# A graph-network kernel on Trainium2: another order of the work in layer 0, and bucket counts on all partitions

## The chip, the cores and the metric

The program runs on one core of a Trainium2 chip. The metric is the device time of one execution in microseconds (us), as the median of several executions. The engines are TensorE (PE in the rows, PEld its weight loads), VectorE (DVE), ScalarE (ACT), GpSimd (POOL) and SyncE (SP, which here only issues loads).

## The reference, cut to what matters

Two graph layers run over 3125 nodes and 53125 edges that are sorted by `dst`. Layer 0 averages the source nodes' rows per `src` and layer 1 is an attention over the edges of each `dst`:

```
agg = segment_sum(x[dst], src)             # layer 0: row = src, col = dst
agg = agg / (deg + 1e-6)
x1  = layernorm(x + relu(concat(x, agg) @ W + b))
loop_attr = segment_sum(edge_attr, dst) / cnt   # layer 1
...                                             # attention over the edges of each dst
out = layernorm(x1 + layer1(x1, edge_attr))
```

The change lies in the function `layer0`. It makes two sums: `src_sum`, the rows of `x` that are gathered by `dst` and summed by `src`, and `attr_sum`, the edge attributes summed by `dst`. The edges come sorted by `dst`, so `attr_sum` can be made at once; for `src_sum` the kernel first has to sort the edges by `src` into 25 buckets of 128 nodes.

## The kernel before

`program` calls `layer0`, `nodes`, `attend` and `finish` one after the other; only `layer0` and its `Plan` are touched. The edges lie in 425 tiles of 125. `Plan` cuts the tiles into five parts (45, 86, 98, 98 and 98 tiles) and sorts each part by itself. For a part p these tasks follow one another:

- **rank**: `mark_buckets` (L594, VectorE) marks in bf16 which bucket each edge of a chunk belongs to; `count_chunk` (L878, TensorE) multiplies the marks by a column of ones and so gets the counts as one row; `scan_chunk` (L609, VectorE) turns the row into running starts, `base_row`; `sum_chunk` multiplies the marks by a triangular matrix, which ranks an edge inside its tile (L888), and adds `base_row` on all partitions by a second product of one row of ones (L889, fp32); `place_chunk` (L618, VectorE) reduces that to each edge's place. A part has three chunks (part 0) or five.
- **perm**: the places are turned into products that permute the edges. For a group of four tiles `make_high` (L644, VectorE) and `make_low` (L496 and L503, ScalarE; in the groups that `by_vector` names L651 and L655 on VectorE) make two one-hot matrices, and `permute` (L906, TensorE) multiplies them. Three buffers (`LB`) hold `low` and `high`. `decode` (L661 to L668, VectorE) reads the result and gives the rows' numbers to GpSimd.
- **gathers**: GpSimd fetches 128 rows of `x` with each indirect DMA (L469), four to a block, 104 blocks in all, into a ring of 16 blocks (`RING_G`). It waits for the part's `decode` and for the ring.
- **count, turn, loc**: small tasks that tell which gathered rows belong to which bucket.
- **pair** (134 of them): `make_onehot_s` (L726, VectorE), `sum_src` (L134 clears a PSUM bank, L985 are four products, TensorE) and `add_src` (L719, VectorE), which adds the bank `ps_g` to `src_sum`. The next `sum_src` waits for that addition, since there is one bank.
- **attr** (113 of them): `make_onehot` (L480 and L485, ScalarE, three buffers `OB`), `sum_attr` (L134 and L969, TensorE, bank `ps_a`) and `add_attr` (L713, VectorE). SyncE loads the attributes into four buffers.
- **tiles, upto, pick, nodes, slots** prepare the edge slots of layer 1 and the numbers that attr needs: five comparisons (L821) and five more (L826) on VectorE, a product over all of them (L1054) and two sets of products `by_slot` (L959, L960) on TensorE.

The order is written by hand: `Plan.steps` makes a list of 109 steps of tasks, and every engine walks that list and issues its own share of each task, in order. In a step all pairs come first, then the attrs, then rank or perm tasks. Before the list starts, part 0 is ranked and permuted by straight code. In the list, VectorE's share of `pair` q is the one-hot of q + 1 and then the addition of q - 1; of `attr` j it is the addition of j - 1; of `perm` i it is `high` of group i + 2. ScalarE's share of `attr` j is the one-hot of j + 2, of `perm` i `low` of group i + 2.

## Time and profile before

| what | us |
|---|---|
| median of 3 runs (1578.56 to 1580.57) | 1579.27 |
| the profiled execution | 1578.68 |
| its span, first to last instruction | 1576.9 |
| layer 0 in it, up to its last addition | 819.4 |
| TensorE busy in the span | 1181.5 (75%) |
| VectorE busy | 1030.9 (65%) |
| ScalarE busy | 946.2 (60%) |
| GpSimd busy | 901.9 (57%) |

No engine is busy all the time. The kernel has stages with different limits, so shares over the whole span say little; layer 0 is read by stretches between the `decode` tasks of its five parts, and in each stretch by what the engines wait for. The granted clock of TensorE (PEclk) has two levels in the rows, 0.5 and 1, which are 1.2 and 2.4 GHz; a mean between them tells how long each held. For the first 154 us no event of the clock is on record, and the rows print 1.00 there.

### The profile page before, as it was taken

The numbers are of one execution on the slowest core, as the hardware profiler recorded it, in microseconds if no ns is written. First come the engines' busy times: TensorE is split into PE (matmuls) and PEld (weight loads), VectorE is DVE, ScalarE is ACT, GpSimd is POOL, SyncE is SP. The second block draws the span as 40 slices with busy tenths as digits, with TensorE's granted clock in tenths as the row PEclk, the third lists the DMA queues.
The fourth block names the chain that finished last, engine by engine and source line by source line (L and its number), as shares of the span: only waits on it lengthen the run. The fifth ranks groups of instructions, "written<-read, shape, count | busy, mean of one in ns | idle before, by whom it ended". The sixth has DMA issues, their size and how long they took to land. (4 is left out here: it accounts for less than half of the span.)

```text
span 1576.9 us, 30126 instructions
## 1 busy us (share of the span) xinstructions
PE 1181.5 (75%) x8100; PEld 1031.9 (65%) x8113; DVE 1030.9 (65%) x2073; ACT 946.2 (60%) x2641; POOL 901.9 (57%) x896
## 2 busy tenths in 40 slices
PE   7587677677766777676669878887878888888860
PEld 6285566556654776566556678787778777777750
DVE  5644444555445553545556568898898888888866
ACT  5174477437974698645514586566666666666515
POOL 0845374575637564755100576777777777777504
PEclk9999688869887897998999989999999999998975
DMA  2120121222312232434311233333333333333101
GB/s 60 41 60 28 39 72 52 66 71 80 99 55 79 68 101 76 131 109 113 89 33 42 59 111 91 95 100 100 96 102 99 102 95 100 100 103 95 43 0 41
DMA packets 154727, 122.13 MB, mean 77 GB/s; under 512 B 19931, under 2 KB 139960, under 8 KB 154568
## 3 DMA queue, kind: packets, MB, share of 16 engines
q1 hardware_dynamic: 126888, 63.47, 14.0%
q0 software_dynamic: 27680, 56.74, 13.1%
q8 instruction: 75, 1.23, 0.3%
q14 instruction: 84, 0.69, 0.1%
HBM read 116.90 MB, written 3.24 MB: 76 GB/s over the span
## 5 line engine op out<-in xcount | busy, mean ns | idle before, releaser
L469 POOL DMA_INDIRECT gathered<-in_x,row_idx x416 | 422.6, 1016 | 333.4 <-issue 118.3
L1402 POOL DMA_INDIRECT xl<-xl_rows,src_idx x429 | 437.7, 1020 | 142.9 <-issue 128.9
L503 ACT ACTIVATE low<-apart_l,value,minus_value 125x128 f32<-125x128 f32 x373 | 153.9, 482 | 59.2 <-PE ps_v L906 56.6
L1680 PE MATMUL ps_cs<-w_e,attr_t 128*125 128x128 f32 x904 | 184.8, 288 | 0.0
L1681 PE MATMUL ps_cs<-src_sum,onehot_ct 128*125 x904 | 184.5, 288 | 0.0
L985 PE MATMUL ps_g<-gathered,onehot_s 128*128 x1056 | 181.1, 327 | 0.0
L985 PEld LDWEIGHTS ps_g<-gathered,onehot_s 128*128 128x128 f32 x1056 | 166.8, 239 | 6.9 <-issue 0.6
L496 ACT ACTIVATE apart_l<-column,low_f 125x128 f32<-125x128 f32 x373 | 118.8, 388 | 73.3 <-DVEq L634 67.4
L906 PE MATMUL ps_v<-high,low 125*128 125x96 f32 (+2 forms) x850 | 140.2, 333 | 27.9 <-ACT low L503 25.9
L906 PEld LDWEIGHTS ps_v<-high,low 125*128 125x128 f32 x850 | 134.8, 247 | 31.8 <-ACT low L503 28.6
L485 ACT ACTIVATE onehot<-apart 125x512 f32<-125x512 f32 x113 | 71.2, 630 | 136.4 <-PE ps_a L969 134.5
L134 PE MATMUL ps_g<-zeros 128*128 128x258 bf16 x264 | 59.8, 315 | 123.5 <-DVE src_sum L719 113.8
L719 DVE TENSOR_TENSOR src_sum<-src_sum,ps_g 128x516 f32 x132 | 90.9, 689 | 87.9 <-PE ps_g L985 78.4
L480 ACT ACTIVATE apart<-column,dst_lo 125x128 f32<-125x128 f32 x452 | 143.7, 389 | 6.1 <-ACT onehot L485 0.4
L1415 ACT ACTIVATE apart<-column,dst_lo 125x128 f32<-125x128 f32 x452 | 144.2, 395 | 5.3 <-PEq L1107 5.2
L1680 PEld LDWEIGHTS ps_cs<-w_e,attr_t 128*125 128x125 f32 x904 | 146.6, 203 | 0.0
L1681 PEld LDWEIGHTS ps_cs<-src_sum,onehot_ct 128*125 128x125 f32 x904 | 145.9, 203 | 0.0
L1426 ACT COPY attr_t<-ps_ce 128x500 f32<-128x500 f32 x113 | 65.0, 575 | 126.6 <-PE ps_ce L1642 126.6
L713 DVE TENSOR_TENSOR attr_sum<-attr_sum,ps_a 128x516 f32 x113 | 77.8, 689 | 96.4 <-PE ps_a L969 95.8
L644 DVE SCALAR_TENSOR_TENSOR high<-iota_k,high_f 125x384 f32<-125x384 f32 (+3 forms) x109 | 55.5, 514 | 122.8 <-PE ps_v L906 121.8
L969 PE MATMUL ps_a<-attr,onehot 125*128 125x129 f32 x904 | 135.7, 298 | 0.0
L1707 PE MATMUL ps_m<-message,onehot_c 125*128 125x136 f32 x904 | 130.3, 288 | 0.0
(316 smaller groups left out, 2310.0 us busy)
## 6 DMA issues: line engine op xcount, KB each, us to landing
attr<-in_ea SPq DMA_DIRECT2D x452, 62.5 KB
attr_c<-in_ea SPq DMA_DIRECT2D x452, 62.5 KB
xl<-xl_rows,src_idx POOLq DMA_INDIRECT x449, 3.0
gathered<-in_x,row_idx POOLq DMA_INDIRECT x416, 2.8
xl_rows<-x_nodes SPq DMA_DIRECT2D x5, 320.0 KB, 2.5
out<-x SPq DMA_DIRECT2D x4, 320.0 KB
out<-x SPq DMA_DIRECT2D x1, 256.0 KB
src_i<-in_src SPq DMA_DIRECT2D x1, 207.5 KB
```

What stands on the lines that cost most here:

```text
L469: pool.indirect_dma_start(out=rows[:, k % (RING_G * U), 0:P], out_offset=None, in_=a["x"], in_offset=bass.IndirectOffsetOnAxis(ap=row_idx[ ...
L480: act.activation(apart[:, u, :], m.column[0:TE, :], ACT.Abs, bias=m.dst_lo[0:TE, j * U + u:j * U + u + 1], scale=-1.0).then_inc(apart_read ...
L496: act.activation(apart_l[:, u, :], m.column[0:TE, :], ACT.Abs, bias=low_f[:, p % 2, t:t + 1], scale=-1.0).then_inc(apart_l_ready, 1)
L503: act.activation(low[n % LB][:, u, :], apart_l[:, u, :], ACT.Relu, bias=value[:, t:t + 1], scale=minus_value[:, t:t + 1]).then_inc(low_rea ...
L906: mm = pe.matmul(ps_v[:, 0:T2], low[n % LB][:, u, :], high[n % LB][:, u, 0:T2], start=(t == 0), stop=(t == plan.sizes[p] - 1), skip_group_ ...
L969: mm = pe.matmul(ps_a[:, bass.ds(places[u], 1), 0:P + 1], onehot[j % OB][:, u, :], attr[j % AB][:, u, :], start=False, stop=(u == U - 1), ...
L985: mm = pe.matmul(bank[:, bass.ds(numbers_of[u], 1), 0:P + 1], onehot_s[q % LB][:, u, :], rows[:, bass.ds(numbers_of[U + u], 1), :], start= ...
L1402: pool.indirect_dma_start(out=xl[off % RING][:, u, :], out_offset=None, in_=m.xl_rows, in_offset=bass.IndirectOffsetOnAxis(ap=m.src_idx[:, ...
L1415: act.activation(apart[:, u, :], m.column[0:TE, :], ACT.Abs, bias=m.dst_lo[0:TE, bass.ds(j * U + u, 1)], scale=-1.0).then_inc(apart_ready, 1)
L1680: pe.matmul(out, attr_t[off % 2][:, u, :], m.w_e[:], start=True, stop=False)
L1681: mm = pe.matmul(out, onehot_t[off % 2][:, u, :], m.src_sum[:, bass.ds(numbers_of["node", off][u], 1), 0:P], start=False, stop=True)
L1707: mm = pe.matmul(ps_m[:, bass.ds(numbers_of["window", w][u], 1), 0:W], onehot[w % RING][:, u, :], message[w % 2][:, u, :], start=False, st ...
```

## The change

`Plan.steps` writes another list, of 110 steps. Inside a step, pairs, attrs, ranks and perms are now spread among one another by a sort key. Pairs start at step 8 instead of 12 and attrs at 17 instead of 12, with other rates. The preparation of the slots moves from steps 0 to 6, in part 1, to steps 11 to 15, among the ranks of part 2. VectorE adds a finished pair or attr at its next task, whatever that is (`add_last`), no longer at the next pair or attr. `by_vector` names 35 groups (6, 8, 7, 7 and 7 of the five parts) instead of 13 (6, 7, 0, 0, 0). `OB` goes from 3 to 4. The banks `ps_v` and `ps_c` become one tensor `ps_w`, and after the last part is sorted every second attr uses it in place of `ps_a`. In the ranks the counts are made on 125 partitions, scanned there (`base_all`), and VectorE adds the base to the ranks before the reduction; the fp32 product L889 is gone, and `sum_chunk` no longer waits for the scan.

```diff
     def by_vector(self, n):
         p, i = self.groups[n]
-        return p == 0 and i % 2 == 0 or p == 1 and i % 3 == 2
+        return i % (2, 3, 4, 4, 4)[p] == 0
...
-        prep = {0: "tiles", 1: "upto", 2: "pick", 4: "nodes", 5: "slots", 6: "numbers"}
+        prep = {11: "tiles", 12: "upto", 13: "pick", 14: "nodes", 15: "slots", 86: "edges", 87: "firsts", 89: "ends 0",
...
-        for j in range(len(plan)):
-            if j >= 12:
-                for _ in range(2):
-                    if pairs <= self.Q and (pairs == self.Q or self.last_gather(pairs) + 2 <= j):
-                        put(j, "pair", pairs)
...
+            pairs_due += 1.45 if j >= 8 else 0.0
...
+            put("pair", some, 0.1)
+            attr_due += 0.0 if j < 17 else 1.15 if j < 75 else 1.6
...
+            put("attr", some, 0.5)
...
+                put("rank", [(p, k) for k in spread(n + 3, rank_at[p], rank_to[p], j)], 0.7)
...
+                put("perm", [(p, k - 2) for k in spread(groups + 2, perm_at[p], perm_to[p], j)], 0.3)
...
+            plan.append([tuple(t[1:]) for t in sorted(items, key=lambda t: t[0])])
...
-    AB, OB, LB = 4, 3, 3
+    AB, OB, LB = 4, 4, 3
...
+        def attr_bank(j):
+
+            return ps_w if j > late and (j - late) % 2 else ps_a
...
-                dve.tensor_tensor_scan(base_row[:, 1 + cols.start:1 + cols.stop], bank[0:1, 0:width],
-                                       m.zeros[0:1, 0:width], base_row[:, cols.start:cols.start + 1], ALU.add,
+                dve.tensor_tensor_scan(base_all[:, 1 + cols.start:1 + cols.stop], bank[0:TE, 0:width],
+                                       m.zeros[0:TE, 0:width], base_all[:, cols.start:cols.start + 1], ALU.add,
...
-                dve.tensor_reduce(place_c[:, c, 0:n], bank[0:TE, 0:width].rearrange("e (b t) -> e t b", t=n), AX.X,
+                link(dve.tensor_tensor(summed_c[:, 0:width], base_all[:, cols], bank[0:TE, 0:width], ALU.add))
+                dve.tensor_reduce(place_c[:, c, 0:n], summed_c[:, 0:width].rearrange("e (b t) -> e t b", t=n), AX.X,
...
+            def add_last(task, k):
...
+                    add_src(k, bases2.pop(k))
...
+                    add_attr(k, bases.pop(k))
...
+                    add_last(*last)
+                    last = (task, which[0]) if task in ("pair", "attr") else (None, 0)
                     if task == "pair":
                         q = which[0]
-                        for k in ((0, 1) if q == 0 else (q + 1,)):
+                        for k in ((0, 1, 2) if q == 0 else (q + 2,)):
...
-                pe.matmul(bank[0:1, 0:width], ones_half[0:TE, 0:1], in_bucket[:, cols], start=True, stop=True).then_inc(
+                pe.matmul(bank[0:TE, 0:width], ones_half[0:TE, 0:TE], in_bucket[:, cols], start=True, stop=True).then_inc(
...
-                pe.wait_ge(scanned, plan.chunk0[p] + c + 1)
-                pe.matmul(bank[0:TE, 0:width], rank[:], in_bucket[:, cols], start=True, stop=False)
-                pe.matmul(bank[0:TE, 0:width], m.ones_row[0:1, 0:TE], base_row[:, cols], start=False, stop=True).then_inc(
+                pe.wait_ge(in_bucket_ready, plan.chunk0[p] + c + 1)
+                pe.matmul(bank[0:TE, 0:width], rank[:], in_bucket[:, cols], start=True, stop=True).then_inc(
```

The list's effect shows in the instructions' order. First TensorE at the end of part 1's ranks and the start of its perms (L888 and L889 are ranks, L926 the starts, L1054 the preparation's sum, L906 perms, L959 and L960 the slots), before:

```order
L888 MATMUL ps_c<-in_bucket,rank 125x430
L889 MATMUL ps_c<-x,ones_row 125x430
L926 MATMUL ps_t<-ones_row,x 25x1
L1054 MATMUL ps_a<-src_sum,ones 128x456 x5
L906 MATMUL ps_v<-high,low 128x84 x4
L960 MATMUL ps_g<-pick,dst_f 125x85
L959 MATMUL ps_g<-pick,dst_f 125x85
```

and in the changed kernel (L912 ranks, L957, L965 and L974 part 0's count, turn and loc, L949 the starts, L929 perms):

```order
L957 MATMUL ps_t<-begun_b,ones 128x68
L912 MATMUL ps_w<-in_bucket,rank 125x430
L902 MATMUL ps_p<-in_bucket,ones_half 125x430
L912 MATMUL ps_w<-in_bucket,rank 125x430 x2
L965 MATMUL ps_t<-ident,src_f 44x128
L949 MATMUL ps_t<-ones_row,x 25x1
L929 MATMUL ps_w<-high,low 128x84 x4
L974 MATMUL ps_t<-pick,src_t 128x68
```

The preparation's products no longer stand ahead of the first perms of part 1, and the ranks lost their second product.

Then VectorE in the perms of part 3 (L726 is the one-hot of a pair, L719 and L713 are the additions of a pair and of an attr, L644 is `high`), before:

```order
L644 SCALAR_TENSOR_TENSOR high<-iota_k,high_f 125x384
L726 SCALAR_TENSOR_TENSOR onehot_s<-column,loc 128x512
L719 ISA
L719 TENSOR_TENSOR src_sum<-src_sum,ps_g 128x516
L713 ISA
L713 TENSOR_TENSOR attr_sum<-attr_sum,ps_a 128x516
L644 SCALAR_TENSOR_TENSOR high<-iota_k,high_f 125x384 x2
```

and in the changed kernel (L744, L737, L731 and L662 in the same roles; L669 and L673 are `low` and the values of a group that VectorE now makes):

```order
L744 SCALAR_TENSOR_TENSOR onehot_s<-column,loc 128x512
L737 ISA
L737 TENSOR_TENSOR src_sum<-src_sum,ps_g 128x516
L662 SCALAR_TENSOR_TENSOR high<-iota_k,high_f 125x384
L669 SCALAR_TENSOR_TENSOR low<-column,low_f 125x512
L673 TENSOR_TENSOR high<-high,value 125x384
L731 ISA
L731 TENSOR_TENSOR attr_sum<-attr_sum,ps_a 128x516
```

The addition of a pair stands right behind that pair's own one-hot task, ahead of the next `high`, and not behind the next pair's one-hot.

Last, VectorE behind the last part's sort, before:

```order
L719 ISA
L719 TENSOR_TENSOR src_sum<-src_sum,ps_g 128x516
L713 ISA
L713 TENSOR_TENSOR attr_sum<-attr_sum,ps_a 128x516
L713 ISA
L713 TENSOR_TENSOR attr_sum<-attr_sum,ps_a 128x516
L726 SCALAR_TENSOR_TENSOR onehot_s<-column,loc 128x512
```

and in the changed kernel:

```order
L737 ISA
L737 TENSOR_TENSOR src_sum<-src_sum,ps_g 128x516
L731 ISA
L731 TENSOR_TENSOR attr_sum<-attr_sum,ps_a 128x516
L731 ISA
L731 TENSOR_TENSOR attr_sum<-attr_sum,ps_w 128x516
L744 SCALAR_TENSOR_TENSOR onehot_s<-column,loc 128x512
```

Two attrs that follow each other no longer share a bank.

## Rows read from the trace of the kernel before

**Rows 1.** Windows, cut at the five decodes: us, busy by engine, PEclk, DMA, GB/s
```profile
0.00:38.30 38.30, 29.82 (x112) 23.90 (x112) 19.71 (x51) 20.01 (x44) 2.96 (x21) 1.00 0.24 62
38.30:132.20 93.90, 69.76 (x248) 53.71 (x249) 45.92 (x111) 45.67 (x118) 51.76 (x44) 1.00 0.15 42
132.20:293.50 161.30, 115.75 (x665) 96.82 (x664) 79.02 (x148) 96.70 (x267) 86.69 (x84) 0.80 0.18 51
293.50:456.90 163.40, 118.62 (x753) 101.38 (x753) 81.82 (x146) 112.76 (x315) 96.43 (x96) 0.81 0.27 77
456.90:615.90 159.00, 116.32 (x753) 100.85 (x753) 81.61 (x146) 113.33 (x316) 95.33 (x96) 0.83 0.28 79
615.90:819.40 203.50, 136.75 (x1027) 121.12 (x1027) 101.71 (x173) 100.97 (x265) 92.43 (x96) 0.93 0.35 97
```

**Rows 2.** Windows of part 3: its perms, then its ranks
```profile
343.00:457.00 114.00, 86.03 (x616) 79.68 (x614) 54.04 (x96) 100.18 (x281) 58.59 (x60) 0.87 0.27 77
...
301.20:343.00 41.80, 27.44 (x96) 16.99 (x97) 23.37 (x40) 9.77 (x26) 32.35 (x32) 0.62 0.27 76
```

**Rows 3.** Waits in layer 0: engine, line, waited for: us in total, times, longest
```profile
PE ps_g L134 <- DVE src_sum L719: 113.8, 75, 5.7
PE ps_a L134 <- DVE attr_sum L713: 26.9, 27, 1.3
...
DVE attr_sum L713 <- PE ps_a L969: 95.8, 58, 4.5
DVE src_sum L719 <- PE ps_g L985: 78.4, 52, 5.0
...
ACT onehot L485 <- PE ps_a L969: 134.5, 53, 12.1
...
POOL gathered L469 <- issue: 118.3, 388, 0.3
...
POOL gathered L469 <- PE ps_g L985: 99.5, 23, 20.3
```

**Rows 4.** Timeline, one round trip: start, us, instruction, idle before it
```profile
254.71 0.69 DVE L719 TENSOR_TENSOR src_sum<-src_sum,ps_g 128x516 f32 x1 [1.00 <-PE ps_g L985]
...
255.77 0.38 PE L134 MATMUL ps_g<-zeros 128*128 128x258 bf16 x2 [1.20 <-DVE src_sum L719]
```

**Rows 5.** Groups of layer 0 by line and form: busy us, mean ns, idle before
```profile
L503 ACT ACTIVATE low<-apart_l,value,minus_value 125x128 f32<-125x128 f32 x373 | 153.9, 482 | 59.2 <-PE ps_v L906 56.6
L480 ACT ACTIVATE apart<-column,dst_lo 125x128 f32<-125x128 f32 x452 | 143.7, 389 | 6.1 <-ACT onehot L485 0.4
L496 ACT ACTIVATE apart_l<-column,low_f 125x128 f32<-125x128 f32 x373 | 118.8, 388 | 73.3 <-DVEq L634 67.4 <-ACT low L503 0.4
...
L485 ACT ACTIVATE onehot<-apart 125x512 f32<-125x512 f32 x113 | 71.2, 630 | 136.4 <-PE ps_a L969 134.5
...
L889 PE MATMUL ps_c<-x,ones_row 1*125 1x490 f32 x30 | 23.8, 883 | 0.0
...
L609 DVE TENSOR_TENSOR_SCAN x<-ps_p,x,zeros 1x490 f32<-1x490 f32 x15 | 18.4, 1224 | 23.2 <-PE ps_p L878 23.1
...
L618 DVE TENSOR_REDUCE place_c<-ps_c 125x98 f32<-125x490 f32 x15 | 9.7, 648 | 14.2 <-PE ps_c L889 14.2
...
L651 DVE SCALAR_TENSOR_TENSOR low<-column,low_f 125x512 f32<-125x512 f32 x13 | 8.9, 685 | 0.0
```

**Rows 6.** Timeline of part 1 and its preparation, columns as in rows 4
```profile
68.53 8.04 POOL L469 DMA_INDIRECT gathered<-in_x,row_idx  x1 [0.30 <-issue]
...
70.51 7.97 PE L1054 MATMUL ps_a<-src_sum,ones 85*128 85x456 f32 x10 [5.32 <-DVE src_sum L821]
...
78.27 1.84 PE L906 MATMUL ps_v<-high,low 125*128 125x84 f32 x8
...
87.52 15.56 PE L906 MATMUL ps_v<-high,low 125*128 125x84 f32 x72
```

**Rows 7.** One line, the gathers: duration ns min/median/max, first and last start us
```profile
L469 POOL DMA_INDIRECT gathered<-in_x,row_idx x416: 938/944/8042, 39.1 to 758.7; - x139
```

More of the change, by code:

```diff
@@ L281, in steps @@
+            j += 1
         return plan
@@ L406, in layer0 @@
         EARLIEST, PRESET = 6, 13
+        order = [task for tasks in steps for task in tasks]
+        late = min(k[1] for k in order[order.index(("loc", NP - 1)):] if k[0] == "attr") + 1
+        def attr_bank(j):
+            return ps_w if j > late and (j - late) % 2 else ps_a
         def sum_bank(q):
```

151 lines of the change are left out of this document (77 added, 74 removed).

## The prediction

> **What bounds the kernel now.** The end of layer 0 is what the change can move, so the first view is the windows cut at the five decodes [rows 1]. The reader is to see that no engine fills a stretch. From the second decode on TensorE is busy 116 to 119 us of some 160 in each part, ScalarE 97 to 113, VectorE about 80, GpSimd 87 to 96; behind the last decode TensorE is busy 137 of 203.5. So layer 0 is bound by in-order engines that wait for each other, not by one of them. Part 3 in two halves shows two limits [rows 2]: in its perms ScalarE is busy 100.2 of 114.0 us (88%), in its ranks TensorE only 27.4 of 41.8, at a granted clock of 0.62.
>
> The second view is what they wait for [rows 3]. TensorE loses 113.8 us in 75 waits before it clears `ps_g` again, because the addition of the pair before is not done, and 26.9 us on `ps_a` in the same way. VectorE in turn waits 78.4 and 95.8 us for the sums that it is to add, and ScalarE 134.5 us for a free one-hot buffer. One round trip can be read in the timeline [rows 4]: the addition starts 1.00 us after VectorE went idle, takes 0.69, and TensorE stood idle 1.20 us before the next clear. GpSimd is the floor: a gather takes 0.944 us [rows 7] and 118.3 / 388 = 0.305 us pass before the next [rows 3], so 1.25 us each, 520 us for 416, and 24 blocks of four, one part, 120 us.
>
> **The change, stretch by stretch.** I take TensorE's busy time of each stretch, change it by what comes and goes, and estimate its idle time, all against the profiled execution's 1578.7 us, 0.6 us under the median. The length of the five decodes' stretches and of the tail is that of layer 0; what comes behind it is the same code and is costed at nothing.
>
> Prices first. Behind the last decode the old list holds 97 pairs and attrs, so one costs TensorE at most 136.75 / 97 = 1.4 us at a clock of 0.93 [rows 1], some 1.5 in the parts and 2.5 at the lower level, and VectorE 0.69 for the addition [rows 4]. The dropped product L889 cost 2 x 0.883 = 1.77 us a chunk [rows 5], 8 to 9 us a part, all of it on the ranks' path since the reduction waits for it. In its place VectorE adds: nearest row the reduction of the same 490 columns, 0.65 us. The scan on 125 partitions is not in the trace: on one it takes 1.22 us [rows 5]. Its lower end is that, its upper end that plus another 0.65; I take the lower, because the reduction's 125 partitions of 490 columns take less than the scan's one, and keep 0.65 x 20 chunks = 13 us for the range. A gain is excluded, as it has the same columns. A group that goes from ScalarE to VectorE takes 4 x (153.9 + 118.8) / 373 = 2.9 us off ScalarE and gives VectorE 0.685 and a multiplication, taken as another 0.685 [rows 5]; seven groups are 20 us and 10 us a part. VectorE, at half of its time [rows 1], has room.
>
> Part 0: three chunks lose a product; two of them are covered by the scans. 1 us less.
>
> Part 1: the preparation leaves. TensorE started the sum L1054 at 70.51, and the first perm came at 78.27; the slots' products fill the time from 80.1 to 87.52 [rows 6]. So 7.8 and 7.4 us go, and 1.2 of L1054's wait. The ranks' five chunks give 5 x (1.77 - 0.65) = 5.6, of which the small tasks of part 0, now among them, take back about 3.5. Pairs 0 and 1 come in, 5 us at the low clock. Sum: 13.5 us less, 80.4. By then the perms run at the pace of ScalarE and TensorE as before.
>
> Part 2: L1054 and the slots arrive, +15 us of TensorE. Between the two decodes the new list has 41 pairs and attrs and the old one 44, -5, and the ranks lose 9: 117 us busy. Idle is 161.3 - 115.8 = 45.5. The round trips inside the perms go, since another task stands between a pair and the next; the ranks keep theirs (count, scan, count), so I take 34. 151, 10 less.
>
> Part 3, counted in the lists likewise: 59 pairs and attrs in place of 53, +9, ranks -8: 119.6 busy. Idle 44.8 becomes 29: about 11 us of round trips and some 5 of waits for ScalarE's `low` go, since ScalarE's work falls from 113 by 20 and rises by 6 for three attrs. What is late next is TensorE itself, at 80%, and in the ranks VectorE. 148.5, 15 less. Part 4: 55 in place of 53, +3, ranks -8: 111 busy, idle 42.7 to 31: 142, 17 less.
>
> Behind the last decode: 90 pairs and attrs in place of 97, -9: 128 busy. The waits for `attr_sum`, nearly all here, end with the second bank. Idle 66.8 could fall to 20, and that would be 148. GpSimd sets a floor beside it: the last part's 96 gathers kept it busy 92.4 us [rows 1], and 96 x 0.305 = 29 pass between them, 122; then the last pair fetched and six others, seven of 1.4 us and two round trips of 1.2, 12: 134 and the landing of the last gather. I take 150, 53.5 less.
>
> The sum is 1 + 13.5 + 10 + 15 + 17 + 53.5 = 110 us: 1578.7 - 110 = 1469. The moved tasks pass three queues. SyncE's attribute loads now wait for the `nodes` task of step 14 instead of 4, but attrs start at step 17 instead of 12; four buffers stand as before. GpSimd gets its rows' numbers earlier with each decode and waits less for the ring. VectorE's additions now stand ahead of the next `high`: if TensorE is late with a sum, that `high` is late too, but it is made two groups ahead.
>
> **The rivals.** *The clock follows.* The granted clock was 0.62 in ranks, 0.87 in perms and 0.93 in the tail [rows 1, 2]. If less idle time lifts parts 2 to 4 from 0.81 to the tail's 0.93, their 117 us of busy time are 102: 15 less in each, 45 in all, 1424; GpSimd's 120 us a part would still fit. Against it: the ranks stay full of short waits. The Trainium skill, "TensorE: Matmul & The Clock Gate", Part 1, says that the low clock is the default and activity lifts it; by that rule this rival is the likeliest and the time would be 1424. The trace agrees in direction, 0.62 beside 66% busy and 0.87 beside 75% [rows 2], and disagrees in that the tail has the highest clock at 67% busy [rows 1].
>
> *The waits change their name.* TensorE waits as long for VectorE in the ranks, for ScalarE or for gathers, and of parts 2 to 4 nothing is won. Then 1 + 13.5 from the first two stretches, 26.9 of `attr_sum` waits and 9 of units remain: 50, 1529. For it: ScalarE waits 134.5 us for TensorE and TensorE for it, which is what coupled engines look like. That the list doesn't spread what it says it spreads would end here too.
>
> *VectorE in lockstep, slower.* Each of 247 additions now blocks VectorE until the sum just issued is done. VectorE's 410 us of layer 0 become 410 + 22 x 1.37 + 23 x 0.65 = 455; the waits are 1.51 and 1.65 us in the mean now [rows 3], and if all 247 have them, 390 us, layer 0 lasts 845, 26 more: 1605. It decides from a mean wait of (819.4 - 455) / 247 = 1.48 us. Against it: a sum takes TensorE 1.4 us or less at the upper clock, as above, and VectorE has a one-hot or a `high` to make meanwhile.
>
> **How the numbers follow.** Forecast 1469 (1440 to 1500): 0.55. Clock follows, 1424: 0.20. Waits change their name, 1529: 0.17. No change within 0.2% (about what a measurement of this kernel can tell): 0.03. Lockstep, 1605: 0.05. The range takes in the first three with the scan's 13 us and the spread of each: 1415 to 1540; outside lie the lockstep, no change, and the outer part of the clock's and the waits' cases, together under 0.2. Faster 0.92, same 0.03, slower 0.05.
>
> **What would show it.** The decodes should come near 37, 118, 269, 417 and 559 us and the last addition near 709. No L1054 should stand ahead of part 1's perms. TensorE's waits for `src_sum` should fall from 113.8 to under 60 us, those for `attr_sum` to a few; ScalarE's busy time in layer 0 by some 60; a scan should take 1.2 us on 125 partitions. Gathers should end within 15 us of layer 0's end, where 60 lie between now [rows 1, 7]. The forecast is wrong if TensorE's idle time in parts 2 to 4 stays above 40 us each (waits renamed), if it is under 20 or the clock over 0.9 (clock follows), or if VectorE's waits for sums grow past 300 us (lockstep).

## The result, and the profile after

The changed kernel takes 1471.97 us (median of 4 runs, 1468.09 to 1476.85) beside 1578.91 (1577.58 to 1580.57) of the kernel before on the same chip: a ratio of 0.9324 (95% interval 0.9294 to 0.9354). The forecast was 1469. The profiled execution took 1472.82 us, 1.8 us more than its span of 1471.0. The total came out within 3 us, but not for the reasons given, so that the closeness is luck: inside the 107 us stands a gain of 98 in one kind of stretch and a loss of 53 in another, and the forecast had neither size.

First the windows, cut at the five decodes as in [rows 1]. Columns: window, us, busy time of PE, PEld, DVE, ACT and POOL, granted clock, DMA share, GB/s.

```profile
0.00:39.30 39.30, 24.19 (x106) 22.86 (x106) 22.41 (x55) 20.01 (x44) 3.07 (x21) 1.00 0.24 60
39.30:112.90 73.60, 47.72 (x218) 41.67 (x219) 46.65 (x104) 41.21 (x113) 45.04 (x44) 1.00 0.14 40
112.90:263.20 150.30, 102.78 (x668) 88.91 (x667) 94.94 (x178) 84.16 (x226) 83.84 (x84) 0.77 0.23 66
263.20:407.70 144.50, 108.41 (x806) 97.27 (x804) 99.24 (x173) 98.78 (x274) 97.73 (x96) 0.87 0.33 91
407.70:551.20 143.50, 106.30 (x773) 96.01 (x771) 94.68 (x166) 99.56 (x277) 95.75 (x96) 0.86 0.33 92
551.20:713.10 161.90, 120.78 (x948) 108.46 (x947) 95.74 (x162) 88.26 (x232) 94.84 (x96) 0.95 0.41 110
```

From decode to decode (the cuts here lie up to 0.4 us later in the decode than those of [rows 1]) parts 1 to 4 are 20.0, 11.0, 18.9 and 15.4 us shorter, the tail 41.7, and part 0 is 0.6 longer. TensorE is busy 77 us less (510.2 in all; 587.0 is the sum of [rows 1]), but it still stands idle 47.5, 36.1 and 37.2 us in parts 2 to 4 and 41.1 in the tail.

A part has two stages, and they went opposite ways. Windows of part 3 before, then after: first the ranks (from the decode of part 2 to the reduction into `place_f`), then the perms (from there to the decode).

```profile
293.50:338.80 45.30, 31.86 (x135) 21.01 (x135) 24.25 (x39) 9.78 (x27) 34.74 (x33) 0.70 0.27 77
338.80:456.90 118.10, 86.76 (x618) 80.37 (x618) 57.57 (x108) 102.99 (x288) 61.69 (x63) 0.86 0.27 77
```

```profile
263.10:319.00 55.90, 34.12 (x187) 28.35 (x188) 34.96 (x51) 13.52 (x36) 42.49 (x43) 0.67 0.30 85
319.00:407.60 88.60, 74.29 (x619) 68.91 (x618) 64.28 (x123) 85.17 (x237) 55.24 (x54) 0.99 0.34 96
```

The perms lost 29.5 us, with ScalarE busy 96% of what is left. The ranks became 10.6 us longer. They hold 16 additions of pairs and attrs where there were 11; TensorE, with 2.3 us more work, now idles 21.8 us there in place of 13.4. The same cut through all traces gives the table on which the rest is built (us of the profiled execution; ranks and perms summed over parts 2 to 4; the edit of each kernel is told below):

| kernel | ratio to before (95%) | end of part 1 | ranks 2-4 | perms 2-4 | tail | end of layer 0 |
|---|---|---|---|---|---|---|
| before | 1 | 132.2 | 122.4 | 361.3 | 203.5 | 819.4 |
| changed | 0.9324 (0.9294-0.9354) | 112.8 | 175.6 | 262.8 | 161.8 | 713.0 |
| old_ranks | 0.9383 (0.9356-0.9410) | 117.9 | 183.7 | 264.3 | 162.2 | 728.0 |
| old_vector | 0.9715 (0.9693-0.9737) | 114.9 | 177.7 | 321.3 | 161.3 | 775.3 |
| old_list | 0.9430 (0.9404-0.9456) | 114.2 | 161.8 | 295.7 | 162.3 | 734.0 |
| old_prep | 0.9323 (0.9281-0.9365) | 132.6 | 159.6 | 263.6 | 161.2 | 716.9 |
| one_attr_bank | 0.9369 (0.9326-0.9412) | 112.6 | 175.6 | 262.7 | 168.7 | 719.6 |
| late_add | 0.9061 (0.9018-0.9105) | 114.1 | 121.8 | 273.8 | 162.1 | 671.7 |
| past_ranks | 0.9019 (0.8978-0.9061) | 112.4 | 127.9 | 264.6 | 161.1 | 666.0 |
| two_banks | 0.9042 (0.9005-0.9079) | 105.4 | 139.9 | 262.6 | 161.8 | 669.6 |
| fewer_gathers | 0.9026 (0.8979-0.9072) | 107.4 | 140.3 | 263.1 | 161.6 | 672.4 |
| fast1 | 0.8902 (0.8842-0.8962) | 110.2 | 122.9 | 281.5 | 141.3 | 655.9 |
| fast2 | 0.8947 (0.8905-0.8988) | 104.9 | 147.2 | 264.7 | 138.9 | 655.7 |
| fast3 | 0.8804 (0.8764-0.8844) | 109.0 | 119.7 | 265.0 | 141.1 | 634.8 |

The change is -19.4 (end of part 1), +53.2 (ranks), -98.5 (perms), -41.7 (tail): -106.4, which is the whole result. A little work also moved between the stages: of the pairs and attrs that are added in parts 2 to 4, 38 now fall into the ranks and 117 into the perms, where it was 23 and 125.

The waits in layer 0, columns as in [rows 3]:

```profile
DVE src_sum L737 <- PE ps_g L1010: 102.1, 70, 9.7
DVE attr_sum L731 <- PE ps_a L996: 80.9, 72, 3.6
...
ACT onehot L499 <- PE ps_a L996: 58.0, 14, 14.0
PE ps_w L912 <- DVE place_c L636: 55.5, 16, 4.7
...
PE ps_g L134 <- DVE src_sum L737: 34.8, 28, 4.3
...
DVE attr_sum L731 <- PE ps_w L996: 19.2, 18, 3.5
...
PE ps_a L134 <- DVE attr_sum L731: 2.2, 2, 1.3
```

Against [rows 3], TensorE's wait for `src_sum` fell from 113.8 to 34.8 us and the one for `attr_sum` from 26.9 to 2.2, ScalarE's for a free one-hot from 134.5 to 58.0 and 16.4. VectorE's own waits for sums rose from 174 to 202 us. And one line stands high that was low before: TensorE waits 55.5 us, 16 times, for `place_c`, the reduction of the chunk before, at the sum of a rank chunk. Before it was:

```profile
PE ps_c L888 <- DVE place_c L618: 19.9, 10, 2.5
```

What VectorE does for a chunk, by form (busy us, mean ns, idle before), answering to L609 and L618 of [rows 5]:

```profile
L623 DVE TENSOR_TENSOR_SCAN x<-ps_p,x,zeros 125x490 f32<-125x490 f32 x15 | 18.5, 1233 | 0.1
L636 DVE TENSOR_REDUCE place_c<-x 125x98 f32<-125x490 f32 x15 | 15.5, 1035 | 0.5
...
L635 DVE TENSOR_TENSOR x<-x,ps_w 125x490 f32<-125x490 f32 x15 | 9.8, 650 | 0.0
```

The scan on 125 partitions takes what it took on one, and the new addition the 0.65 us that the forecast gave it. The reduction, which now reads the sum from SBUF, went from 0.648 to 1.035 us. The trace of before had a row that prices this: the reduction into `place_f`, of the same size and stride, reads SBUF there too, and takes 1.033.

```profile
L627 DVE TENSOR_REDUCE place_f<-place_c 125x98 f32<-125x490 f32 x3 | 3.1, 1033 | 0.1
```

One cycle of part 3's ranks shows how the two engines stand (timeline: start, us, instruction, idle before and its releaser). VectorE first, then TensorE:

```profile
290.06 1.03 DVE L636 TENSOR_REDUCE place_c<-x 125x98 f32<-125x490 f32 x1
291.01 0.68 DVE L744 SCALAR_TENSOR_TENSOR onehot_s<-column,loc 128x512 f32<-128x512 f32 x1
294.52 0.69 DVE L737 TENSOR_TENSOR src_sum<-src_sum,ps_g 128x516 f32 x1 [2.83 <-PE ps_g L1010]
295.13 1.23 DVE L623 TENSOR_TENSOR_SCAN x<-ps_p,x,zeros 125x490 f32<-125x490 f32 x1
296.28 0.64 DVE L635 TENSOR_TENSOR x<-x,ps_w 125x490 f32<-125x490 f32 x1
296.96 1.03 DVE L636 TENSOR_REDUCE place_c<-x 125x98 f32<-125x490 f32 x1
301.63 0.69 DVE L731 TENSOR_TENSOR attr_sum<-attr_sum,ps_a 128x516 f32 x1 [3.64 <-PE ps_a L996]
```

```profile
291.15 0.67 PE L912 MATMUL ps_w<-in_bucket,rank 125*125 125x490 bf16 x1 [4.29 <-DVE place_c L636]
291.61 0.61 PE L902 MATMUL ps_p<-in_bucket,ones_half 125*125 125x490 bf16 x1
292.02 0.64 PE L134 MATMUL ps_g<-zeros 128*128 128x258 bf16 x2
292.45 1.92 PE L1010 MATMUL ps_g<-gathered,onehot_s 128*128 x8
298.05 0.67 PE L912 MATMUL ps_w<-in_bucket,rank 125*125 125x490 bf16 x1 [3.67 <-DVE place_c L636]
```

TensorE waits at the chunk's sum until VectorE has reduced the chunk before (291.1). Then it does that sum, a count and a pair, at the low clock; VectorE has nothing to do but to wait for that pair, 2.83 us, because its addition now stands first. Only then come the scan, the base and the reduction, while TensorE stands idle 3.67 us. The two hardly ever work at once, and the chunk takes 6.9 us (from 291.15 to 298.05). Such a ring, in which each of two engines waits for what the other makes only after its own wait, is called the loop below.

### The profile page after: what moved, and what is told of

The parts are those of the page before. It is cut to its first block and busy times, and to the rows that moved or that the text cites. A ratio compares the mean times of both kernels' runs of the same rounds, so it can differ in the third digit from the quotient of the medians.

```text
span 1471.0 us, 29934 instructions
## 1 busy us (share of the span) xinstructions
PE 1106.2 (75%) x8067; PEld 988.3 (67%) x8067; DVE 1074.9 (73%) x2140; ACT 888.7 (60%) x2481; POOL 896.0 (61%) x896
## 5 line engine op out<-in xcount | busy, mean ns | idle before, releaser
L737 DVE TENSOR_TENSOR src_sum<-src_sum,ps_g 128x516 f32 x132 | 91.1, 690 | 109.3 <-PE ps_g L1010 102.1
L1010 PE MATMUL ps_g<-gathered,onehot_s 128*128 x1056 | 162.4, 303 | 0.2 <-DVE onehot_s L744 0.2
L929 PE MATMUL ps_w<-high,low 125*128 125x96 f32 (+2 forms) x850 | 136.5, 321 | 33.5 <-ACT low L517 21.7
L929 PEld LDWEIGHTS ps_w<-high,low 125*128 125x128 f32 x850 | 128.5, 235 | 39.0 <-ACT low L517 26.5
L1010 PEld LDWEIGHTS ps_g<-gathered,onehot_s 128*128 128x128 f32 x1056 | 149.0, 217 | 6.3 <-issue 1.1
L510 ACT ACTIVATE apart_l<-column,low_f 125x128 f32<-125x128 f32 x293 | 93.1, 388 | 68.7 <-DVEq L652 64.8
L731 DVE TENSOR_TENSOR attr_sum<-attr_sum,ps_a 128x516 f32 x92 | 63.7, 692 | 83.7 <-PE ps_a L996 80.9
L517 ACT ACTIVATE low<-apart_l,value,minus_value 125x128 f32<-125x128 f32 x293 | 120.8, 482 | 6.5 <-PE ps_w L929 4.2
L1731 PEld LDWEIGHTS ps_m<-message,onehot_c 125*128 125x128 f32 x904 | 115.6, 193 | 5.5
L1666 PE MATMUL ps_ce<-ident,attr_c 125*128 125x125 f32 x452 | 73.2, 287 | 54.6 <-issue 46.7
L996 PE MATMUL ps_a<-attr,onehot 125*128 125x129 f32 x736 | 104.1, 287 | 0.0
```

The costliest lines, as they stand in the source:

```text
L510: act.activation(apart_l[:, u, :], m.column[0:TE, :], ACT.Abs, bias=low_f[:, p % 2, t:t + 1], scale=-1.0).then_inc(apart_l_ready, 1)
L517: act.activation(low[n % LB][:, u, :], apart_l[:, u, :], ACT.Relu, bias=value[:, t:t + 1], scale=minus_value[:, t:t + 1]).then_inc(low_rea ...
L929: mm = pe.matmul(ps_v[:, 0:T2], low[n % LB][:, u, :], high[n % LB][:, u, 0:T2], start=(t == 0), stop=(t == plan.sizes[p] - 1), skip_group_ ...
L996: mm = pe.matmul(bank[:, bass.ds(places[u], 1), 0:P + 1], onehot[j % OB][:, u, :], attr[j % AB][:, u, :], start=False, stop=(u == U - 1), ...
L1010: mm = pe.matmul(bank[:, bass.ds(numbers_of[u], 1), 0:P + 1], onehot_s[q % LB][:, u, :], rows[:, bass.ds(numbers_of[U + u], 1), :], start= ...
L1731: mm = pe.matmul(ps_m[:, bass.ds(numbers_of["window", w][u], 1), 0:W], onehot[w % RING][:, u, :], message[w % 2][:, u, :], start=False, st ...
```

## Experiments: what the ranks lost

Of the runs below, unless told otherwise, each is the changed kernel with one edit, timed in 3 rounds beside the kernel before.

**The additions everywhere one step later** (`late_add`): VectorE adds at the next pair or attr, not at the next task of any kind.

```
-                    add_last(*last)
-                    last = (task, which[0]) if task in ("pair", "attr") else (None, 0)
+                    if task in ("pair", "attr"):
+                        add_last(*last)
+                        last = (task, which[0])
```

> The changed kernel, in which VectorE adds a pair's or an attr's sum only at the next pair or attr, as before, not at the next task of any kind; the list is as changed. Theory, the place of the addition is half of what breaks the round trips: TensorE's next clear waits 1.2 us or more again where a perm lay between, in some 130 of 247 cases: 1472 + 0.7 x 130 = 1563 at most, 1500 likely. Rival, an addition that comes later finds its sum finished, so that VectorE waits less (218 us for sums in the changed kernel) and its high come earlier: 1465 to 1475.

The ratio is 0.9061, some 41 us faster than the change. The theory on record, that the early addition is half of what breaks the round trips and the late one costs some 28 us, is wrong; the rival (1465 to 1475) had the reason right and was far too mild. VectorE's waits for `src_sum` fell from 102.1 to 55.4 us. The table says where: the ranks fell from 175.6 to 121.8 us, the perms rose by 11.

**Only past the ranks** (`past_ranks`): the same, for ranks alone.

```
-                    add_last(*last)
-                    last = (task, which[0]) if task in ("pair", "attr") else (None, 0)
+                    if task != "rank":
+                        add_last(*last)
+                        last = (task, which[0]) if task in ("pair", "attr") else (None, 0)
```

> The changed kernel (1472 us) with one edit: where the task behind a pair or an attr is a rank's, VectorE does the rank's scan, marks and reduction first and adds the sum at the next task that is no rank. Among perms and in the tail the additions stay where the change put them. Theory, the 39 us that the late additions won everywhere lie in the ranks, where a VectorE that waits for a sum holds the place_c that TensorE waits for ahead of that sum: part 3's ranks go from 50 us to 40 as there, the same 10 in parts 2 and 4, and 1430 to 1440 in all. Rival, they lie among the perms, where a waiting VectorE holds up high: 1460 to 1472. In between, half in each: 1450.

The ratio is 0.9019, 48 us faster, and all of it lies in the ranks (175.6 to 127.9); the perms keep their time. Windows of part 3's ranks and perms in this kernel, columns as above:

```profile
248.10:288.90 40.80, 26.56 (x180) 22.12 (x181) 34.35 (x51) 13.52 (x36) 31.06 (x31) 0.90 0.32 94
288.90:379.20 90.30, 80.45 (x636) 75.88 (x636) 64.41 (x122) 86.69 (x241) 68.32 (x66) 0.93 0.37 104
```

And VectorE's timeline in the same place as above:

```profile
273.16 0.64 DVE L635 TENSOR_TENSOR x<-x,ps_w 125x490 f32<-125x490 f32 x1
273.84 1.03 DVE L636 TENSOR_REDUCE place_c<-x 125x98 f32<-125x490 f32 x1
274.79 0.68 DVE L737 TENSOR_TENSOR src_sum<-src_sum,ps_g 128x516 f32 x1
275.66 1.24 DVE L623 TENSOR_TENSOR_SCAN x<-ps_p,x,zeros 125x490 f32<-125x490 f32 x1 [0.19 <-PE ps_p L903]
276.81 0.64 DVE L635 TENSOR_TENSOR x<-x,ps_w 125x490 f32<-125x490 f32 x1
```

VectorE is busy 34.35 of 40.80 us here, as much work as before the edit (34.96) in 15 us less: the chunk shown takes 3.65 us from reduction to reduction, and the addition finds its sum done. TensorE's clock rose from 0.67 to 0.90, so that its busy time fell by 7.6 of those 15 us. The clock rose together with the shorter waits; how much of the gain would be there without it no run separates.

**The other end of the same cycle** (`two_banks`): the additions stay, but the sum of a chunk no longer waits for the reduction of the chunk before, and the base is added in place, so that the reduction reads PSUM.

```
-                bank = SUM_BANKS[c] if p == 0 else ps_c
+                bank = SUM_BANKS[c] if p == 0 else (ps_c, ps_v)[c % 2]
...
-                    pe.wait_ge(chunk_placed, plan.chunk0[p] + c)
+                    pe.wait_ge(chunk_placed, plan.chunk0[p] + max(c - 1, 0))
+                    pe.wait_ge(decoded, p)
...
-                link(dve.tensor_tensor(summed_c[:, 0:width], base_all[:, cols], bank[0:TE, 0:width], ALU.add))
-                dve.tensor_reduce(place_c[:, c, 0:n], summed_c[:, 0:width].rearrange("e (b t) -> e t b", t=n), AX.X,
+                link(dve.tensor_tensor(bank[0:TE, 0:width], base_all[:, cols], bank[0:TE, 0:width], ALU.add))
+                dve.tensor_reduce(place_c[:, c, 0:n], bank[0:TE, 0:width].rearrange("e (b t) -> e t b", t=n), AX.X,
...
```

> The changed kernel with VectorE's addition of the base written back into the bank, so that the reduction reads PSUM (forecast 0.64 us in place of the 1.035 from SBUF), and with the sums of a part's chunks alternately in ps_c and ps_v, so that a sum waits for the reduction two chunks back. Theory, TensorE's 55.5 us of waits for place_c are what the ranks lost in place of the product: 8 us from the reduction and 20 to 35 from the waits, 1430 to 1445. Rival: the wait moves on to the scan that the next count needs, or to the additions that hold VectorE, and only the reduction's 8 us are won: 1464. Rival: nothing, 1472.

The ratio is 0.9042, 45 us faster, as the first theory had it: 36 of them in the ranks of parts 2 to 4, 7 in part 1. The reduction by form in layer 0 of this kernel, then two of its waits:

```profile
L633 DVE TENSOR_REDUCE place_c<-ps_w 125x98 f32<-125x490 f32 x15 | 10.0, 668 | 0.5
```

```profile
PE ps_p L899 <- DVE x L622: 27.5, 16, 2.2
...
PE ps_w L910 <- DVE place_c L633: 7.7, 9, 2.7
```

TensorE's wait for `place_c` went from 55.5 to 7.7 us; a good quarter of it, 13.6 us, moved on to the scan that the next count needs (13.9 to 27.5). The reduction alone, 0.37 us shorter in each of 20 chunks, is worth an estimated 7 us. So the cycle can be cut at either end, and either cut wins much the same in all, 48 or 45 us: it was one loop of two waits. In the ranks of parts 2 to 4 alone the later addition wins 48 and the second bank 36.

**The old ranks** (`old_ranks`): counts on one partition, the base joined by the float32 product, the reduction from PSUM; all else as changed.

```
...
-                pe.wait_ge(in_bucket_ready, plan.chunk0[p] + c + 1)
-                pe.matmul(bank[0:TE, 0:width], rank[:], in_bucket[:, cols], start=True, stop=True).then_inc(
+                pe.wait_ge(scanned, plan.chunk0[p] + c + 1)
+                pe.matmul(bank[0:TE, 0:width], rank[:], in_bucket[:, cols], start=True, stop=False)
+                pe.matmul(bank[0:TE, 0:width], m.ones_row[0:1, 0:TE], base_row[:, cols], start=False, stop=True).then_inc(
                     chunk_summed, 1)
...
```

> The changed kernel (1472 us, layer 0 ends at 713) with the ranks of before: counts on one partition, scanned there, the base joined by the float32 product with the row of ones, the reduction straight from PSUM. List, VectorE groups, second bank and preparation stay as changed. Forecast's theory: the dropped product is 1.77 us a chunk on the ranks' path and comes back 20 times, 35 us, while VectorE loses the addition (0.65 a chunk) and the longer reduction (1.035 in place of 0.64), 21 us: 14 us more, 1486. Rival 1, TensorE's work in the ranks is hidden behind other waits: 1472 or less, because VectorE becomes 21 us lighter. Rival 2, the product also drags the granted clock: more than 35, over 1507.

The ratio is 0.9383, 9 us slower than the change where the forecast's theory had 14; neither rival holds. In the profiled execution layer 0 is 15.0 us longer, 8 in the ranks of parts 2 to 4 and 5 in part 1. TensorE is busy 567.4 us in place of 510.2, 44 of these 57 us with the float32 product: 57 us of busy time came back for 15 us of time, and the wait for `place_c` fell from 55.5 us to 36.8.

```profile
PE ps_w L908 <- DVE place_c L632: 36.8, 16, 3.2
```

So the new ranks are a gain, but a small one. The longer reduction and the second step lie on VectorE, the engine for which the ranks wait.

## Experiments: what the perms won

**The old choice of VectorE's groups** (`old_vector`):

```
-        return i % (2, 3, 4, 4, 4)[p] == 0
+        return p == 0 and i % 2 == 0 or p == 1 and i % 3 == 2
```

> The changed kernel with the old choice of the groups whose one-hots VectorE makes (none in parts 2 to 4). ScalarE gets 7 groups x 2.9 = 20 us more in each of parts 2 to 4. Theory that ScalarE bounds the perms (85.3 of 87.7 us in part 3's, 97%): each of these parts grows by 15 to 20, 1520 in all. Rival, that the perms are bound by the round trips between TensorE and VectorE and ScalarE's load follows: TensorE waits only some 12 us for low in part 3, and the time grows by under 10: 1480.

The ratio is 0.9715: 62 us slower, more than the theory that ScalarE bounds the perms had given, and more than half of the whole gain. The perms are 58.5 us longer. The 21 groups that went back to ScalarE hold 78 tiles, and its busy time for `low` grew by 58.7 us (213.9 to 272.6) for 80, 0.73 a tile: 57 us for the 78. Part 3's perms:

```profile
342.90:450.80 107.90, 80.34 (x609) 73.10 (x609) 57.24 (x108) 104.50 (x292) 52.09 (x54) 0.94 0.28 79
```

ScalarE is busy 97% of it, at a granted TensorE clock of 0.94 and with TensorE idle 27.6 us. So with the new order inside a step the perms last as long as ScalarE's work, and what goes to it lengthens them one for one.

**The old order inside a step** (`old_list`): each step's pairs, then its attrs, then all else; no task changes its step.

```
-            plan.append([tuple(t[1:]) for t in sorted(items, key=lambda t: t[0])])
+            plan.append([tuple(t[1:]) for t in sorted(items, key=lambda t: ("pair", "attr").index(t[1]) if t[1] in ("pair", "attr") else 2)])
```

> The changed kernel with each step's tasks sorted as before: its pairs, then its attrs, then everything else; which task is in which step doesn't change. Forecast's theory: the round trips of 2.9 us return inside the perms, some 11 us in each of parts 2 to 4, and a few in the tail: 1472 + 38 = 1510. Rival, the clock follows: with the idle time the granted clock of the perms falls from 1.00 to the 0.87 of before as well, and TensorE's 73 us a part get 10 longer: 1540. Rival, the order inside a step is worth nothing since each engine has queued work: 1472 to 1480.

The ratio is 0.9430, 17 us slower. The order is worth 33 us in the perms (295.7 beside 262.8) and gives 14 of it back in the ranks; the tail doesn't care (162.3 beside 161.8). By parts the perms are 15.9, 5.1 and 11.9 us longer and the ranks 10.0, 0.6 and 3.3 shorter. Part 2's two numbers are in part one shift: the slots' products run from 163.4 to 171.2 in the changed kernel, ahead of the end of its ranks at 176.9, but from 165.6 to 176.5 in this one, mostly behind it (168.3). Over whole parts the order is worth 5.9, 4.6 and 8.6 us. The loop in the ranks is there with either order: TensorE waits 12.8 us for `place_c` in part 3's ranks with the old one and 14.2 with the new. The rival with the clock fell: part 3's perms have 0.94 in place of 0.99, and 5 us more.

## Experiments: part 1 and the tail

**The preparation where it was** (`old_prep`):

```
-        prep = {11: "tiles", 12: "upto", 13: "pick", 14: "nodes", 15: "slots", 86: "edges", 87: "firsts", 89: "ends 0",
+        prep = {0: "tiles", 1: "upto", 2: "pick", 4: "nodes", 5: "slots", 86: "edges", 87: "firsts", 89: "ends 0",
```

> The changed kernel with the preparation (tiles, upto, pick, nodes, slots) back in steps 0 to 5, ahead of and among part 1's perms. Forecast's theory: it costs part 1 16 us and gives part 2 back TensorE's 15 us of sums and products, of which the rest of part 2 had hidden some 5: part 1 ends 16 later, part 2 is 10 to 15 shorter, in all 1473 to 1478. Rival: in part 2 the preparation is dearer than in part 1, because ScalarE stands 38 us behind the wait for pick, in order, with the next low and one-hots behind it: then the old place is the better one, 1460 or less. Rival on the other side: the preparation is hidden in part 2, and the whole 16 are lost: 1488.

The ratio is 0.9323, the change's own 0.9324. Part 1 is 19.8 us longer and the ranks of part 2 16.2 shorter. The move is worth 20 us in part 1, and part 2 pays nearly all of it back, though TensorE is busy only 37 of the 64 us of its ranks: idle time in a chain of waits took up nothing of a step that was put into the same queues. VectorE's timeline in part 2 of the changed kernel shows two long waits there:

```profile
140.83 0.69 DVE L737 TENSOR_TENSOR src_sum<-src_sum,ps_g 128x516 f32 x1 [9.72 <-PE ps_g L1010]
...
173.48 0.69 DVE L737 TENSOR_TENSOR src_sum<-src_sum,ps_g 128x516 f32 x1 [8.01 <-PE ps_g L1010]
```

In both cases the pair stands behind the preparation on TensorE (the sum L1078 from 130.6 to 138.5, the slots' products to 171.2), and VectorE, which adds it first, does nothing else meanwhile. That is in part the early addition again: in `past_ranks` the two waits behind the preparation are 6.3 and 3.8 us. No run has the old place together with the later addition, so whether the move pays without the loop is open. The forecast's theory had the time nearly right (1473 to 1478; measured 1475.88).

**One bank for the attrs of the tail** (`one_attr_bank`):

```
-            return ps_w if j > late and (j - late) % 2 else ps_a
+            return ps_a
...
-                pe.wait_ge(attr_added, j + 1 if j <= late else j)
+                pe.wait_ge(attr_added, j + 1)
```

> The changed kernel without the second bank behind the last decode: every attr sums in ps_a, and its clear waits for the addition of the attr before. Forecast's theory: the waits for attr_sum that ended with the second bank (26.9 us before) come back for the 47 attrs of the tail: the tail goes from 162 to between 177 and 187, 1487 to 1497 in all. Rival: the tail is bound by its gathers, which end 124 us after the decode, and by the 14 pairs that stand behind them; then a wait for attr_sum is taken from other waits and the time stays within 5 us of 1472.

The ratio is 0.9369, 7 us slower, which alone the two intervals don't tell apart; but the other stages keep their times within 0.2 us and the tail takes 168.7 in place of 161.8. Its waits for `attr_sum` come back to 19.3 us, 17 more than in the changed kernel for 7 us of time, so that some 60% of them only take the place of other waits. What the tail still waits for shows in the end of the changed kernel's TensorE timeline; the last gather ended at 675.6 us, and 12 pairs and 8 attrs were added behind it:

```profile
697.74 0.38 PE L134 MATMUL ps_g<-zeros 128*128 128x258 bf16 x2 [1.07 <-DVE src_sum L737]
697.95 1.11 PE L1010 MATMUL ps_g<-gathered,onehot_s 128*128 x8
700.18 0.38 PE L134 MATMUL ps_g<-zeros 128*128 128x258 bf16 x2 [1.11 <-DVE src_sum L737]
700.39 1.08 PE L1010 MATMUL ps_g<-gathered,onehot_s 128*128 x8
702.46 0.59 PE L134 MATMUL ps_g<-zeros 128*128 128x258 bf16 x2 [0.98 <-DVE src_sum L737]
```

The list has no attr left for these pairs, so that each pays its round trip again, 2.3 to 2.4 us a pair and 3.3 (to the next clear at 705.76) once the clock has fallen.

**Fewer gathers** (`fewer_gathers`): on top of `two_banks`. Late additions and two banks both stopped near 130 us for parts 3 and 4, close to the 120 us that the gathers of a part need at 1.25 us each, and that had to be told from the other engines' pace.

```
-                for u in range(U):
+                for u in range(U if j < RING_G else 3):
...
-                pe.wait_ge(row_in[last % RING_G], 16 * U * (last // RING_G + 1))
+                pe.wait_ge(row_in[last % RING_G], 16 * (U + 3 * (last // RING_G)))
```

> The two banks (1430 us; its parts 3 and 4 took 132.7 and 128.2 us) in which GpSimd, from the 17th block on, fetches three rows of four; the fourth slot of a block keeps the row that was there, so this computes wrong sums. TensorE's, VectorE's and ScalarE's work is unchanged. Theory, that late additions and two banks both stop near 130 us a part because the gathers need 126 (97 busy and 29 between them): the floor falls to 95, parts 3 and 4 go down to 115 to 120, and with 15 us less in part 2 and the tail the whole is 1385 to 1400. Rival, that ScalarE and TensorE hold these parts where they are and GpSimd merely follows: parts 3 and 4 stay within 3 us of 130, 1420 to 1430.

The ratio is 0.9026 beside 0.9042 of `two_banks`: no difference. Parts 3 and 4 with three quarters of the gathers:

```profile
249.20:381.90 132.70, 102.77 (x806) 93.43 (x805) 97.26 (x174) 98.87 (x274) 73.18 (x72) 0.95 0.31 88
381.90:510.90 129.00, 103.66 (x773) 94.04 (x772) 92.39 (x167) 99.61 (x276) 72.97 (x72) 0.87 0.32 90
```

GpSimd works 73 us in place of 97, and nothing moves, as the rival had it; its last gather ends 54 us ahead of layer 0's end, and the tail is 161.6 as ever. The theory of the gathers' floor fell: neither these parts nor the tail are bound by GpSimd.

## Experiments: a faster kernel

Three kernels put the findings together: two banks with the in-place base, every third group of parts 2 to 4 by VectorE, 1.3 attrs a step up to the last decode and 1.35 behind it (38 left for the tail in place of 47), and two banks for the pairs behind the last attr. `alone` in the lines below is the first pair behind the last attr. The three differ in the place of the addition.

```
-        return i % (2, 3, 4, 4, 4)[p] == 0
+        return i % (2, 3, 3, 3, 3)[p] == 0
...
-            attr_due += 0.0 if j < 17 else 1.15 if j < 75 else 1.6
+            attr_due += 0.0 if j < 17 else 1.3 if j < 75 else 1.35
...
-            return ps_a if q >= Q - U and q % 2 else ps_g
+            return ps_a if q >= alone and q % 2 else ps_g
```

`fast1` adds late everywhere:

> The late addition (1433 us, layer 0 ends at 672) with more: two banks and the shorter reduction in the ranks, every third group of parts 2 to 4 by VectorE in place of every fourth, attrs at 1.3 a step in place of 1.15 up to the last decode and 1.35 behind it (38 attrs in the tail in place of 47), and the pairs behind the last attr alternately in two banks. Theory that the perms are bound by ScalarE and the tail by TensorE's lag behind the gathers: parts 3 and 4 go from 131 to the gathers' 125, part 2 loses 8, the tail goes from 162 to 145: 1395. Rival, the gathers and TensorE's extra attrs hold the parts where they are and the tail loses only 9 x 1.4 us: 1420. Rival, more groups on VectorE bring the lockstep back: 1440 or more.

The ratio is 0.8902. The tail fell to 141 us, 4 less than forecast, but the perms grew to 281.5: TensorE waited 64.8 us for `src_sum`.

`fast2` adds at the next task of any kind:

> The two banks in the ranks with the shorter reduction, every third group by VectorE, 1.3 and 1.35 attrs a step, the pairs behind the last attr in two banks, and the addition at the next task of any kind, as in the changed kernel. In the kernel of these edits with late additions TensorE waited 64.8 us for src_sum. Theory, with the ranks freed of the wait for place_c the early addition is the better one: that wait falls to 35, part 1 is 5 us shorter, parts 2 to 4 stay near 130 to 135 by the gathers: 1395 to 1400. Rival, VectorE's lockstep costs as much again: 1410 or more.

The ratio is 0.8947, beside `fast1` no difference that the intervals show. The wait for `src_sum` is 35.4 us, and the perms are short again (264.7), but the ranks cost 147.2: the loop is weaker with two banks, not gone. The rival had it.

`fast3` adds past the ranks' tasks:

> The same edits, and the addition waits past a rank's task: at the next task that is no rank. Theory, a rank's scans and reductions must not stand behind a sum, while among perms the early addition is right: each rank stage 4 to 6 us shorter than with the early addition everywhere, 1380 to 1390, as far as the gathers' floor of some 126 us a part lets it. Rival, floor: parts 3 and 4 stay where they are and only parts 1 and 2 gain, within 6 us of the version without it.

The ratio is 0.8804 (1392.66 us beside 1581.14): 5.6% faster than the changed kernel, and the best here. Against `fast2` the ranks fell from 147.2 to 119.7 us, 9 a part where 4 to 6 were forecast, and the perms kept their time. The tail is 20 us shorter than the changed kernel's in all three; which of its two edits, fewer attrs or two banks for the pairs, brings that no run separates. Its windows of parts 2 to 4 and of the tail:

```profile
109.10:244.30 135.20, 103.24 (x688) 90.58 (x687) 96.04 (x185) 81.22 (x218) 85.21 (x84) 0.84 0.27 77
244.30:370.60 126.30, 103.81 (x837) 95.68 (x836) 100.58 (x181) 99.75 (x276) 96.85 (x96) 0.96 0.40 109
370.60:493.80 123.20, 101.07 (x811) 93.43 (x809) 96.39 (x174) 101.03 (x280) 94.79 (x94) 0.96 0.42 114
493.80:634.80 141.00, 106.11 (x857) 95.73 (x857) 89.44 (x153) 71.01 (x187) 97.37 (x100) 0.96 0.42 112
```

Parts 3 and 4 are now within 3 to 6 us of the gathers' 120 and run at a clock of 0.96.

## Why the prediction was right, and where it was not

**The base** was sound: from its own time the profiled execution of before lost 105.9 us, and layer 0 106.4; what comes behind it did not move.

**Parts 2 to 4** were forecast at -10, -15 and -17 and came to -11.0, -18.9 and -15.4. The division behind these numbers was wrong four times, and the errors cancelled; that the sums fit is luck.
- *The relief of ScalarE.* The forecast gave it "some 5 of waits for ScalarE's `low`" a part. It is worth 19.5 a part (`old_vector`), all that it takes off ScalarE. The step that failed is the reading of [rows 2]: ScalarE busy 88% of the perms was noted, and then TensorE's idle time was cut up by what ended it. Once the new order had taken round trips out of the perms, ScalarE was their limit, busy 97% without the relief. What the relief would give with the old order and its 88% no run shows.
- *The ranks.* The forecast took the dropped product as a gain of 8 to 9 us a part, "all of it on the ranks' path". `old_ranks` gives 8 for the three parts together. The product left the engine that was waiting, and the addition and the longer reduction that took its place went to the one that was waited for. The forecast did not ask where the reduction would read from, though the 1.033 us of a reduction from SBUF stood in the same trace.
- *The lockstep.* It was a rival with 0.05, for all of layer 0 at once, and in the mean it did not come: (102.1 + 80.9 + 19.2) / 247 = 0.82 us a sum, under the 1.48 from which it was to decide. But it came in one stage, the ranks: in part 3's VectorE waits 20.5 us for 16 sums, 1.28 each. What spoke against it was that "a sum takes TensorE 1.4 us or less" and VectorE has something to do meanwhile. In the ranks a sum stands behind a chunk that itself waits for VectorE, and VectorE has nothing. It costs 48 us (`past_ranks`), and was not in the sum of the forecast.
- *The round trips in the perms.* 11 a part were forecast. `old_list` gives 33 in the perms of the three parts, a part of it the slots' products that change sides, and 19 over whole parts. The size was nearly right in the perms and too large for the parts.

The perms' 98.5 us are 58.5 of ScalarE's relief, up to 33 of the order and some 7 that no run separates. The ranks' 53.2 don't divide so: the later addition takes 48 of them away, the old place of the preparation 16, the old order 14, and the old ranks add 8; the sum is over 53, since these costs run through the same waits.

**Part 1** was forecast at -13.5 and is -20.0. The preparation is worth 19.8 (`old_prep`) where 16.4 were summed, and the ranks 5.1 (`old_ranks`) where 5.6 were. If these add up, some 5 us are left for part 0's small tasks and pairs 0 and 1 together, where 8.5 were set. Part 0 is 0.6 longer instead of 1 shorter: the three bases and the longer reductions put 2.4 us on VectorE.

**The tail** was forecast at 150 and is 161.8. The waits for `attr_sum` ended as foreseen, but their end brought 7 us (`one_attr_bank`), not their 26.9: other waits took their place, among them the loads of `attr`, for which TensorE waits 14.2 us and waited none before. The sum for the end of it had seven pairs behind the last gather, where 12 pairs and 8 attrs stood; the gathers end 37.4 us ahead of the end, not 15. The floor of 134 by the gathers held nothing (`fewer_gathers`). Of the 41.7 us won, 7 are the bank and 9 tasks of 1.34 us 12; the other 22 no run separates (two more changes act there: pairs' one-hots two ahead in place of one, and a fourth buffer for the attrs').

**The clock** rival came half true: perms went from 0.86 to 0.99 in part 3, ranks from 0.70 down to 0.67. It did not set the time of the perms: at the same 0.94 those of part 3 take 107.9 us in `old_vector` and 93.7 in `old_list`, and those of part 4 take 88.0 in the change, where part 3's take 88.6 at 0.99. It did shorten TensorE's work: behind the second decode its busy time fell by 49 us where the forecast had 12, and its idle time by 38 where the forecast had 84 (199.8 by [rows 1], 116 forecast, 161.9 now).

**What was to show it:** `src_sum` waits under 60 (34.8), `attr_sum` to a few (2.2), ScalarE's busy time down by 60 (57.5), a scan of 1.2 us on 125 partitions (1.233), no L1078, the old L1054, ahead of part 1's perms: all as said. The decodes came near 39, 113, 263, 408 and 551 us and the last addition at 713, each within 10 of its forecast. TensorE idle over 40 us in part 2 (47.5) and gathers that end 37 us early were not as said, and pointed at two of the terms that were off, the ranks and the tail.

## What to carry to other kernels

When two in-order engines feed each other, look for the pair of waits that closes a loop: a result that engine A adds early, which engine B can only make after something that A does next. Such a loop shows in the timeline as waits of the two engines that alternate (here 2.83 and 3.67 us). It can be cut at either end, and cutting both gives little more: the ranks of parts 2 to 4 took 127.9 and 139.9 us with one cut and 119.7 with both (`fast3`, which has other edits too). And price work taken off an engine by its share of the stretch, not by the waits that name it: with ScalarE at 97% of the perms all of it came off the time, while 57 us of busy time on TensorE, which waits in many places, were worth 15.

## What the hardware showed

- A reduction over 125 x 490 float32 with the same stride (98 elements between the values of a group) took 0.648 us from PSUM before, 1.035 from SBUF in the changed kernel, 0.668 from PSUM again in `two_banks`. The reduction into `place_f`, from SBUF with the same stride, took 1.033 before. The contiguous addition of the same 490 columns takes 0.650. The Trainium skill, "SBUF — State Buffer", "Door 1: The DMA port swizzle", says that SBUF is read in lines of 16 bytes and that an access that crosses to a new line pays; the SBUF rows agree in direction, though no run has a contiguous reduction to set beside them. It gives PSUM lines of 8 bytes and names matmuls as what a non-contiguous access slows; VectorE's strided read of PSUM shows nothing of them here.
- A scan of 490 columns takes 1.233 us on 125 partitions and 1.224 on one [rows 5].
- TensorE's granted clock in part 3's ranks was 0.67 with TensorE busy 61% of the stretch, and 0.90 in `past_ranks` with 65%, where waits of 3.7 to 4.3 us had become 0.9 to 2.6.
